# Routing three of four batches of the first expert stage inside the end of attention, with eleven of their twelve scatters left to the stage

## The chip, the cores and the metric

The kernel runs on one core of one Trainium2 chip. The metric is the device time of one execution in microseconds (us). A core has five engines that run side by side and wait for each other through semaphores: PE (TensorE, matmuls), DVE (VectorE), ACT (ScalarE), POOL (GpSimd) and SP (SyncE, which here only issues DMAs). Each engine runs its own instructions strictly in the order in which they are written.

## What is computed

The reference is a chain of four layers on `x` of shape (4, 512, 128), that is 2048 tokens of 128 features, each added to its input:

```python
x = x + _L0_attn_ref(_layernorm(x), ...)   # causal attention, 16 heads of 8, with a tanh term in the scores
x = x + _L0_ffn_ref(_layernorm(x), ...)    # 8 experts of width 352, each token to its best expert (argmax)
x = x + _L1_attn_ref(_layernorm(x), ...)   # state space scan: 256 channels, 16 states
x = x + _L1_ffn_ref(_layernorm(x), ...)    # 8 experts, the two best of each token, weighted
```

The second layer is the one whose routing is moved:

```python
routing_indices = jnp.argmax(jnp.einsum('sbh,eh->sbe', hidden_states, router_w), axis=-1)
for e in range(E):
    xe = jnp.where((routing_indices == e)[..., None], hidden_states, 0.0)
    g, u = xe @ gate_w[e].T, xe @ up_w[e].T
    out = out + jnp.where((routing_indices == e)[..., None], (silu(g) * u) @ down_w[e].T, 0.0)
```

## The kernel before

The four layers are four blocks, one after the other, and at the end of a block all engines meet. The residual stream `x_sb` stays in SBUF as 16 tiles of 128 tokens (`NT` = 16), four tiles to a batch (`TT` = 4, `B` = 4).

**Attention** (`attention`) works through 16 groups of four heads (`NG` = 4 groups for each batch), in steps `t` from -2 to 17. In step `t` the engines work on several groups at once: the row maxima of group `t + 2` (PE `maximum_unit`, L635 and L637; DVE `maximum`, L352), the scores of group `t` (PE `scores_unit`, L607 and L609, through a ring of two PSUM banks; ACT `exponential`, L493), and the product with V and the output of group `t - 1` (PE `probs_values`, L580; ACT `group_out`, L499; PE `turn_outputs`, L587; DVE `outputs`, L375 and L376). The maxima of group `t + 1` are split in three parts by five small DVE operations (`maximum_parts`, L361 to L365) at unit 1 of DVE's step; PE turns them (`turn_maxima`, L568) at unit 3 of its own, ahead of the scores of that unit, and waits for them there. When a batch is complete, `turn_heads` (L593), `outputs_turned` (L504), `project` (L600) and `residual` (L384) finish it; for the last batch that is step 17, with nothing left beside it. In steps 14 to 17 there are no maxima left to make, so DVE has little to do.

**An expert stage** (`region_ffn`, with the helper class `Regions`) first routes. For each of the four batches: DVE takes the layer norm (`stats_of` L740 and L743, `normalise` L756 and L758), with the square root on ACT (`std_of`, L751); PE turns the rows (`turn`, L772) and ACT copies them out (`turned`, L776); PE makes the logits (`logits_of`, L781); DVE picks the expert (`choose`, L789 to L800); PE counts ranks (`ranks_of`, L812 and L814); DVE works out each token's place in the sorted order (`place`, L823 to L828). Then POOL scatters every tile of 128 rows to its places in DRAM with an indirect DMA (`scatter`, L840): 16 for the first stage (tag `f0`), 32 for the second (tag `f1`, top_k = 2). Beside this, SP loads the weights of all eight experts (`weights`, L735), writes constant rows to spare tiles (`fill`, L724), and, once all places are known, pads each expert's part with eight writes of constant rows (`fill_up`, L732). POOL makes the constants (`constants`, L705 to L718): the padding rows first, all else after them, and ACT's first square root waits for all of them. SP waits for every scatter and every padding write (L914, L915), and only then loads the first sorted tile (`xs`, L921). From there a loop of 23 steps (39 in the second stage) runs the experts.

The order of each engine's work is written out by hand; DVE's order in routing is `stats` 0 and 1, `normalise` 0 and 1, `stats` 2, `choose` 0, `stats` 3, `normalise` 2, `place` 0, and so on.

Of the kernel before, what the change touches and what calls it, by code (L numbers as in the profile page):

```python
# [3 lines left out]

# [20 lines left out]
RING = 4  # L25
ROW = D + 4
# [95 lines left out]
def attention(nc, x_sb, A, packs, C):  # L122
# [7 lines left out]
    with ExitStack() as ctx:  # L130
# [4 lines left out]
        w = {n: C[n] for n in ("wq", "wk", "wv", "wo", "J")}  # L135
# [7 lines left out]
        feat, rest = sb("feat", [P, 4, S]), sb("rest", [P, 4, S])  # L143

        parts = sb("parts", [P, 4, 3, S], BF16)
# [95 lines left out]

        block = ctx.enter_context(nc.Block())
# [31 lines left out]
        def _(pool):  # L274
# [21 lines left out]
            for b in range(1, B):  # L296
# [5 lines left out]
                bias_in(b)  # L302

        @block.vector
        def _(dve):
# [15 lines left out]
            nc.vector.tensor_scalar(wqs[:], w["wq"][:], QK_SCALE, None, ALU.mult).then_inc(consts_ready, 1)  # L321
# [64 lines left out]

            for x in range(4):
# [8 lines left out]
            for t in range(FIRST, LAST + 1):  # L396
# [33 lines left out]
        def _(act):  # L430
# [81 lines left out]
            for t in range(FIRST, LAST + 1):  # L512
                jobs = pe_jobs(t)
                for u in range(ST_UNITS):
# [7 lines left out]
                    if u == 3 and 0 <= t - 1 < NQ:  # L522
                        group_out(t - 1)

        @block.tensor
        def _(pe):
# [25 lines left out]
            def keys(b):  # L552
                return mm(misc[:], w["wk"][:], xnT[:], start=True, stop=True)

            def values(b):
                for t in range(TT):
                    last = mm(misc[:, tiles[t]], xnT[:, tiles[t]], w["wv"][:], start=True, stop=True)
                return last

            def entangle(b):  # L560
                pe.wait_ge(tq_ready, b + 1)
                return mm(misc[:], w["J"][:], tanh_q[:], start=True, stop=True)
# [34 lines left out]
            def project(b):  # L597
                pe.wait_ge(*misc_read(misc_turn("OnT", b)))
                for t in range(TT):
                    last = mm(misc[:, tiles[t]], OnT[:, tiles[t]], w["wo"][:], start=True, stop=True)  # L600
# [38 lines left out]

            for job in MISC[:5]:  # L640
                side(*job)
            for t in range(FIRST, LAST + 1):
# [8 lines left out]
                for u in range(ST_UNITS):  # L651
                    for job in jobs[u]:
# [8 lines left out]

class Regions:


    def __init__(self, nc, ctx, tag, top_k, C):
# [3 lines left out]
        self.CONSTS = 7 + top_k  # L669
        self.KT = top_k * NT  # L670
        self.KB = top_k * TT
# [5 lines left out]
        self.w_all = sb("w_all", [P, E, 3 * IP])  # L677
        self.pad = sb("pad", [P, self.SPARE, ROW])
        self.rows = sb("rows", [P, B, top_k, TT, ROW])
# [3 lines left out]
        self.stats, self.mv = sb("stats", [P, B, TT, 6]), sb("mv", [P, B, TT, 2])  # L683
        self.std, self.rstd = sb("std", [P, B, TT]), sb("rstd", [P, B, TT])
        self.xnT = sb("xnT", [P, 2, S])
        self.logits, self.score = sb("logits", [P, TT, E]), sb("score", [P, TT, E])
        self.best = sb("best", [P, TT, 1])
# [1057 lines left out]
```

## Time and profile before

| what | value |
|---|---|
| time, median of three runs | 758.77 us (758.68 to 761.82) |
| the profiled execution | 760.06 us |
| its span, first to last instruction | 758.0 us |
| mean granted clock of TensorE | 0.893 |
| busy share: PE, DVE, ACT, POOL | 76%, 66%, 50%, 46% |
| attention, last residual ends | 247.4 us |
| first expert stage, first sorted tile asked for | 284.7 us |
| second expert stage, first sorted tile asked for | 649.7 us |

All times below are us from the start of the span of the profiled execution. A granted clock of 1.00 is TensorE's 2.4 GHz, 0.50 is 1.2 GHz. "Busy" leaves out waiting. A row of the timeline merges equal instructions that follow each other; the count is the number after the last x. The bracket at its end says how long the engine had been idle and what released it.

### The profile page before, as it was taken

How to read it: one execution, taken by the hardware profiler on the slowest of the kernel's cores; microseconds unless marked ns; L12 is line 12 of the kernel's file. 1: busy time of each engine (PE TensorE's matmuls, PEld its weight loads, DVE VectorE, ACT ScalarE, POOL GpSimd, SP SyncE). 2: the span in 40 equal slices, each digit the busy share in tenths (PEclk: the TensorE clock that was granted, in tenths of full speed). 3: DMA queues.
4: the chain of work that ended last, by engine and by line, in shares of the span. 5: the costliest groups of instructions: out<-in, count | busy, mean ns of one | idle time of the engine just before them, and what ended most of it. 6: DMA issues, size and time to landing. Idle time of an engine off the chain costs nothing. (4 is left out here: it accounts for less than half of the span.)

```text
span 758.0 us, 13567 instructions
## 1 busy us (share of the span) xinstructions
PE 577.6 (76%) x4426; PEld 442.5 (58%) x4426; DVE 503.9 (66%) x1025; ACT 377.0 (50%) x772; POOL 347.8 (46%) x315
## 2 busy tenths in 40 slices
PE   2288999999997518992689989989979430599990
PEld 0145555556554418991277777877867320599990
DVE  7477778687650744555389889889898781266653
ACT  2124665756565203442678777886746210244442
POOL 6204032050000362553299778777783177255551
PEclk9998999999999557995989999999999655699996
DMA  2704013040000722212231321320330622122216
GB/s 89 202 7 164 3 62 109 3 141 30 3 2 2 281 80 53 59 45 62 69 114 45 97 91 36 106 93 29 128 98 1 256 80 71 43 65 64 59 47 176
DMA packets 52265, 59.96 MB, mean 79 GB/s; under 512 B 6032, under 2 KB 39632, under 8 KB 52208
## 3 DMA queue, kind: packets, MB, share of 16 engines
q1 hardware_dynamic: 47808, 50.70, 21.3%
q0 software_dynamic: 4160, 8.37, 3.3%
q8 instruction: 29, 0.48, 0.2%
q14 instruction: 28, 0.23, 0.1%
q10 hardware_dynamic: 240, 0.20, 0.1%
HBM read 35.94 MB, written 10.51 MB: 61 GB/s over the span
## 5 line engine op out<-in xcount | busy, mean ns | idle before, releaser
L1435 POOL TENSOR_TENSOR m_inflow<-m_dx,m_b_all 128x1024 f32<-128x1024 f32 x64 | 152.2, 2405 | 55.9 <-DVE m_state L1398 22.7
L1398 DVE TENSOR_TENSOR_SCAN m_state<-m_decay,m_inflow 128x1024 f32<-128x1024 f32 x64 | 145.3, 2283 | 17.9 <-POOL m_inflow L1435 7.4
L1621 PEld LDWEIGHTS m_z<-pack_later_f,m_state 128*128 128x128 f32 x1024 | 125.5, 195 | 39.1 <-issue 25.2
L1621 PE MATMUL m_z<-pack_later_f,m_state 128*128 128x128 f32 x1024 | 128.3, 280 | 11.8 <-DVE x_sb L1387 6.5
L352 DVE TENSOR_REDUCE a_row_max<-a_mx 128x2 f32<-128x256 f32 (+3 forms) x128 | 102.4, 820 | 47.4 <-PE a_mx L637 47.0
L493 ACT ACTIVATE a_probs<-a_st 128x512 f32<-128x512 f32 x160 | 91.8, 596 | 69.8 <-PE a_st L609 67.7
L1552 ACT ACTIVATE m_decay<-m_rate,m_a_neg 128x511 f32<-128x511 f32 x128 | 83.4, 693 | 21.5 <-DVE m_state L1398 21.2
L635 PE MATMUL a_mx<-a_KA,a_QA 96*128 96x128 bf16 (+3 forms) x256 | 67.4, 317 | 16.7 <-DMA a_QA<-a_parts 12.5
L607 PE MATMUL a_st<-a_QA,a_KA 99*128 99x512 bf16 (+3 forms) x256 | 66.4, 305 | 7.3 <-ACT a_probs L493 7.1
L1006 DVE TENSOR_TENSOR f_hid<-f_sg,f_p_u 128x384 f32<-128x384 f32 x62 | 34.4, 554 | 55.8 <-PE f_p_u L1167 55.7
L1115 POOL DMA_INDIRECT f1r_pair_y<-f_y,f_pair x39 | 39.8, 1021 | 40.0 <-ACT f_y L1073 38.9
L1167 PE MATMUL f_p_g<-f_xsT,f_w_now 128*128 128x128 f32 x372 | 55.9, 289 | 0.0
L236 POOL TENSOR_TENSOR a_rest<-a_feat,a_parts 128x512 f32<-128x512 f32 x12 | 14.4, 1199 | 88.5 <-DVE a_parts L342 88.5
L1156 PE MATMUL f_p_turn<-pack_first_f,f_xs 128*128 128x128 f32 x62 | 17.7, 285 | 48.1 <-DMA f_xs<-f1r_sorted_x 32.5
L637 PE MATMUL a_mx<-pack_first_bf 128*128 128x128 bf16 x256 | 53.9, 230 | 0.0
L1167 PE MATMUL f_p_u<-f_xsT,f_w_now 128*128 128x128 f32 x372 | 53.5, 282 | 0.0
L1176 PE MATMUL f_p_y<-f_w_now,f_hid 128*128 128x128 f32 x372 | 51.8, 276 | 0.9 <-ACT f_y L1073 0.9
L1167 PEld LDWEIGHTS f_p_g<-f_xsT,f_w_now 128*128 128x128 f32 x372 | 49.0, 201 | 0.7
L1061 ACT COPY f_xsT<-f_p_turn 128x128 f32<-128x128 f32 x62 | 16.4, 265 | 65.7 <-PE f_p_turn L1156 65.1
L1167 PEld LDWEIGHTS f_p_u<-f_xsT,f_w_now 128*128 128x128 f32 x372 | 48.5, 199 | 0.0
L609 PE MATMUL a_st<-pack_first_bf 128*128 128x128 bf16 x256 | 48.1, 222 | 0.0
L635 PEld LDWEIGHTS a_mx<-a_KA,a_QA 96*128 96x128 bf16 x256 | 26.2, 102 | 37.0 <-DMA a_QA<-a_parts 12.8
(240 smaller groups left out, 1047.0 us busy)
## 6 DMA issues: line engine op xcount, KB each, us to landing
m_b_all<-m_b_kept SPq DMA_DIRECT2D x64, 256.0 KB, 3.1
a_QA<-a_parts SPq DMA_DIRECT2D x44, 128.0 KB
a_KA<-a_parts SPq DMA_DIRECT2D x44, 128.0 KB
f0r_w_all<-in_f_w SPq DMA_DIRECT2D x8, 576.0 KB, 8.0
f1r_w_all<-in_f_w SPq DMA_DIRECT2D x8, 576.0 KB, 8.2
f_xs<-f1r_sorted_x SPq DMA_DIRECT2D x39, 66.0 KB, 1.9
f_back<-f1r_pair_y SPq DMA_DIRECT2D x8, 256.0 KB, 4.9
f_xs<-f0r_sorted_x SPq DMA_DIRECT2D x23, 66.0 KB, 1.9
```

Of the source, the lines that this page charges most:

```text
L352: nc.vector.reduce_max(row_max[:, q % 2, r, 2 * p:2 * p + 2], mx[:, m % 2, :, 0:P * (r + 1)], AX_X).then_inc(mx_read, 1)
L493: nc.scalar.activation(dst, src, ACT.Exp).then_inc(exp_done, 1)
L607: mm(out, KA[0:ROWS + 3, b % 2, h, j * P:(j + 1) * P], QA[0:ROWS + 3, b % 2, h, j * P:S], start=True, stop=False)
L609: return mm(out[:, 0:P], ident_b[:], mask_k[:], start=False, stop=True)
L635: mm(mx[:, m % 2, a, 0:P * (r + 1)], QA[0:ROWS, b % 2, h, tiles[r]], KA[0:ROWS, b % 2, h, 0:P * (r + 1)], start=True, stop=False)
L637: last = mm(mx[:, m % 2, a, tiles[r]], ident_b[:], mask_q[:], start=False, stop=True)
L1167: last = mm(to[:, k, c:c + P], w_now[:, r, w0 + c:w0 + c + P], xsT[:, k, :], start=True, stop=True)
L1176: last = mm(p_y[:], hid[:, r % 2, c:c + P], w_now[:, r, 2 * IP + c:2 * IP + c + P], start=(c == 0), stop=(c == IP - P))
L1398: nc.vector.tensor_tensor_scan(state[:, i % 3, :, :].rearrange("p h t -> p (h t)"), decay[:, i % 2, :, :].rearrange("p h t -> p (h t)"), i ...
L1435: nc.gpsimd.tensor_tensor(inflow[:, k, :, :], dx[:, b % 2, :, :], b_all[:, k, :] .rearrange("p (o t) -> p o t", o=1) .broadcast_to([P, HAL ...
L1552: last = nc.scalar.activation(decay[:, i % 2, half, 1:], rate[:, b % 2, half, 1:], ACT.Exp, scale=a_neg[:, half, n:n + 1])
L1621: last = mm(z[:, i % 2, t * P:(t + 1) * P], state[:, i % 3, half, t * P:(t + 1) * P], w_out[:, half, :], start=(half == 0), stop=(half == ...
```

## The change

The constants, buffers and semaphores of `Regions` are split, so that a part of the tokens (a `Work`: its first tile, its number of tiles, its own small buffers) can be routed anywhere. The first expert stage now has two of them: tiles 0 to 11 (batches 0 to 2) as one piece inside attention, and tiles 12 to 15 in the stage. The buffers of the first piece are carved out of attention's own `feat`, `rest` and `parts`, which are free once the last batch is stacked, and its results are written to attention's four `mx` banks, free once the last maximum is read.

```diff
+            pool.wait_ge(later_in, 32)
+            R.constants(pool)
+            pool.wait_ge(lo_ready, 4 * B)
+            R.row_constants(pool, w)
+            for v in early:
+                R.scatter(pool, w, v)
...
+            def host(t, i):
+                if (t, i) == (LAST - 3, 0):
+                    dve.wait_ge(*misc_read(misc_turn("out", w.n // TT - 1)))
+                    dve.wait_ge(stacked, all_stacked)
+                    dve.wait_ge(lo_ready, 4 * B)
+                    R.stats_of(dve, w, x_sb, link)
+                    R.rstd_by_newton(dve, w, link)
+                if (t, i) == (LAST - 3, 6):
+                    R.normalise(dve, w, x_sb)
+                if (t, i) == (LAST - 1, 0):
+                    for n in range(w.n // TT):
+                        dve.wait_ge(R.turns, n + 1)
+                        nc.vector.tensor_copy(w.xnT[:, n * S:(n + 1) * S], free_banks[:, n * S:(n + 1) * S]
+                                              ).then_inc(R.xnT_ready, 1)
+                if (t, i) == (LAST - 1, 3):
+                    dve.wait_ge(later_in, 32)
+                    dve.wait_ge(R.logits, w.n // TT)
+                    R.choose(dve, w, routed, link)
+                if (t, i) == (LAST - 1, 6):
+                    R.place(dve, w, ranked, link, False)
...
                 for i in range(MX_UNITS):
+                    host(t, i)
                     if t + 2 < NQ:
                         maximum(t + 2, i)
                     if i == 1 and 0 <= t + 1 < NQ:
...
+            R.sqrt_table(act)
...
+            def host(t, u):
+                for n, at in enumerate(((LAST - 1, 0), (LAST - 1, 0), (LAST - 1, 1))):
+                    if (t, u) == at:
+                        pe.wait_ge(mx_read, MX_UNITS * NQ)
+                        R.turn(pe, w, free_banks, TT * n, TT * (n + 1))
+                for n, at in enumerate(((LAST - 1, 3), (LAST - 1, 4), (LAST - 1, 5))):
+                    if (t, u) == at:
+                        pe.wait_ge(later_in, 32)
+                        pe.wait_ge(R.xnT_ready, n + 1)
+                        R.logits_of(pe, w, routed, TT * n, TT * (n + 1))
+                if (t, u) == (LAST - 1, 8):
+                    pe.wait_ge(R.logits_read, 1)
+                    R.ranks_of(pe, w, ranked)
```

`LAST` is 17, and `early` is `range(EARLY)` with `EARLY` = 1, one scatter. The first `host` is DVE's, the second PE's; each is called at the head of every unit of a step. `sqrt_table` stands behind ACT's last step. The square root of the first piece is made on DVE, with four rounds of Newton's method on 128x12 tiles:

```diff
+    def rstd_by_newton(self, dve, w, link):
+        nc, var, y, t = self.nc, w.std, w.rstd, w.pos_f
+        dve.wait_ge(self.mv_ready, w.first + w.n)
+        link(nc.vector.tensor_scalar(var[:], w.mv[:, :, 1], EPS, None, ALU.add))
+        link(nc.vector.tensor_scalar(w.pos[:], var[:].bitcast(U32), 1, None, ALU.logical_shift_right))
+        link(nc.vector.tensor_copy(t[:], w.pos[:]))
+        link(nc.vector.tensor_scalar(y[:].bitcast(U32), t[:], -1.0, float(0x5f3759df), ALU.mult, ALU.add))
+        link(nc.vector.tensor_scalar(var[:], var[:], -0.5, None, ALU.mult))
+        for _ in range(4):
+            link(nc.vector.tensor_tensor(t[:], y[:], y[:], ALU.mult))
+            link(nc.vector.tensor_tensor(t[:], t[:], var[:], ALU.mult))
+            link(nc.vector.scalar_tensor_tensor(out=y[:], in0=t[:], scalar=1.5, in1=y[:], op0=ALU.add, op1=ALU.mult))
```

The expert stage, both times it is called (`waiting` is the eleven scatters in the first stage and empty in the second; `own` is the last batch in the first stage and all four in the second):

```diff
-            R.fill(sp)
             for e in range(E):
                 R.weights(sp, A, e)
-            R.fill_up(sp)
+            R.fill(sp, works)
+            R.fill_up(sp, works)
...
-            R.constants(pool)
-            for b in range(B):
-                for v in range(R.KB):
-                    R.scatter(pool, b, v)
+            for w, v in waiting:
+                R.scatter(pool, w, v)
+            if not hosted:
+                R.constants(pool)
+            for w in own:
+                R.row_constants(pool, w)
+            R.pad_constants(pool, works)
+            for w in own:
+                for v in range(w.KB):
+                    R.scatter(pool, w, v)
...
-            R.stats_of(dve, 2, x_sb, link)
-            choose(0)
-            R.stats_of(dve, 3, x_sb, link)
-            R.normalise(dve, 2, x_sb, link)
-            place(0)
...
+            for w, nxt in zip(own, own[2:] + [None, None]):
+                if nxt is not None:
+                    R.stats_of(dve, nxt, x_sb, link)
+                choose(w)
+                if nxt is not None:
+                    normalise(nxt)
+                place(w)
```

`constants` is now four small operations (two memsets, `first`, `base`), and ACT's square root and its table wait for these four alone. The padding rows are made in `pad_constants`, and `fill` waits for it. ACT's order in the second stage puts `std` of batch 2 ahead of `again` of batch 1.

## Rows read from the trace of the kernel before

**Rows 1.** Window, attention's step 14: start:end, length, busy PE, PEld, DVE, ACT, POOL, clock, DMA.

```profile
220.00:230.00 10.00, 8.00 (x77) 3.80 (x74) 2.66 (x9) 7.30 (x14) 0.00 (x0) 1.00 0.01 3
```

**Rows 2.** Timeline of DVE, steps 13 to 14: start, length, engine, line, operation.

```profile
221.27 0.18 DVE L361 TENSOR_SCALAR a_max_rest<-a_row_max 128x16 f32<-128x16 f32 x1
...
222.11 0.17 DVE L365 TENSOR_TENSOR a_max_parts<-a_max_rest,a_max_parts 128x16 bf16<-128x16 f32 x1
```

**Rows 3.** Timeline of PE, step 14.

```profile
224.14 0.39 PE L568 MATMUL a_misc<-pack_first_bf,a_max_parts 128*12 128x128 bf16 x4
```

**Rows 4.** Timeline of DVE, the layer norm's statistics of four tiles.

```profile
247.76 0.87 DVE L740 BATCH_NORM_STATS2 f0r_stats<-x_sb 128x6 f32<-128x128 f32 x4 [0.32 <-PEq L130]
248.66 0.38 DVE L743 BATCH_NORM_AGGREGATE f0r_mv<-f0r_stats 128x2 f32<-128x6 f32 x4
```

**Rows 5.** Timeline of PE, after a pause in the scan stage.

```profile
379.28 2.07 PE L1621 MATMUL m_z<-pack_later_f,m_state 128*128 128x128 f32 x8 [5.36 <-DVE m_state L1398]
```

**Rows 6.** Windows within that pause and after it, columns as in rows 1.

```profile
377.00:378.00 1.00, 0.00 (x0) 0.00 (x0) 1.00 (x1) 0.04 (x1) 1.00 (x1) 0.84 0.06 23
384.00:385.00 1.00, 1.00 (x6) 0.50 (x6) 1.00 (x5) 0.26 (x1) 1.00 (x1) 0.75 0.12 23
```

**Rows 7.** Timeline of PE and DVE, attention's last chain.

```profile
238.65 2.36 PE L580 MATMUL a_pv<-a_probs,a_V 128*32 128x512 f32 x32 [0.69 <-ACT a_probs L493]
243.21 0.63 PE L593 MATMUL a_misc<-pack_first_f,a_O 128*128 128x128 f32 x4 [0.77 <-DVE a_O L376]
244.65 2.05 PE L600 MATMUL a_misc<-pack_first_f,a_OnT 128*128 128x128 f32 x8 [0.82 <-ACT a_OnT L504]
246.74 0.69 DVE L384 TENSOR_TENSOR x_sb<-a_misc,x_sb 128x512 f32<-128x512 f32 x1 [3.68 <-PE a_misc L600]
```

**Rows 8.** Timeline of PE: L600 at full clock, eight tiles' logits at half.

```profile
215.68 1.16 PE L600 MATMUL a_misc<-pack_first_f,a_OnT 128*128 128x128 f32 x8
254.88 3.54 PEld L781 LDWEIGHTS f_p_g<-pack_later_f,f0r_xnT 128*128 128x128 f32 x16
```

**Rows 9.** Timeline of DVE, one linked operation of routing at 32 and at 64 columns.

```profile
270.54 0.19 DVE L796 TENSOR_TENSOR f0r_score<-f0r_score,pack_later_f 128x32 f32<-128x32 f32 x1
605.16 0.23 DVE L825 TENSOR_TENSOR f1r_place<-f1r_place,f1r_onehot 128x64 f32<-128x64 f32 x1
```

**Rows 10.** Timeline of POOL, first expert stage (of 16 scatters the first, third and last).

```profile
247.72 1.75 POOL L705 MEMSET f0r_pad<- 128x1980 f32 x1 [81.47 <-POOLq L130]
250.03 0.27 POOL L712 TENSOR_SCALAR f0r_rows<-pack_later_f 128x16 uint32<-128x16 f32 x1
261.94 1.12 POOL L840 DMA_INDIRECT f0r_sorted_x<-f0r_rows,f0r_pos  x1 [10.83 <-DVE f0r_pos L827]
...
264.65 0.98 POOL L840 DMA_INDIRECT f0r_sorted_x<-f0r_rows,f0r_pos  x1 [0.30 <-issue]
...
281.14 0.96 POOL L840 DMA_INDIRECT f0r_sorted_x<-f0r_rows,f0r_pos  x1 [0.31 <-issue]
```

**Rows 11.** Timeline of SP, first expert stage.

```profile
249.88 0.40 SPq L724 DMA_DIRECT2D f0r_sorted_x<-f0r_pad  x1
274.19 8.13 SPq L732 DMA_DIRECT2D f0r_sorted_x<-f0r_pad  x8
284.71 4.83 SPq L921 DMA_DIRECT2D f_xs<-f0r_sorted_x  x5
```

**Rows 12.** Waits of SP, 240 to 300: who waited for whom, us, times, longest.

```profile
SPq L915 <- DMA f0r_sorted_x<-f0r_pad: 1.6, 1, 1.6
```

**Rows 13.** Window while the expert weights are loaded, columns as in rows 1.

```profile
251.00:262.00 11.00, 6.71 (x33) 5.88 (x33) 8.10 (x44) 2.24 (x7) 0.17 (x2) 0.50 0.99 360
```

**Rows 14.** Timeline of DVE and POOL, second expert stage (32 scatters follow the last row).

```profile
594.24 0.18 DVE L756 RECIPROCAL f1r_rstd<-f1r_std 128x4 f32<-128x4 f32 x1 [1.61 <-ACT f1r_std L751]
602.50 0.86 DVE L740 BATCH_NORM_STATS2 f1r_stats<-x_sb 128x6 f32<-128x128 f32 x4
606.14 1.07 POOL L840 DMA_INDIRECT f1r_sorted_x<-f1r_rows,f1r_pos  x1 [12.36 <-DVE f1r_pos L827]
```

More of the change, by code:

```diff
@@ L25 @@
 RING = 4
+EARLY = 1
 ROW = D + 4
@@ L119, in layer_norm_stats, with attention @@
     return mv, rstd, stats_of, std_of, rstd_of
-def attention(nc, x_sb, A, packs, C):
+def attention(nc, x_sb, A, packs, C, feat, rest, parts, R, w, early):
     with ExitStack() as ctx:
@@ L785, in choose, with turn @@
-    def choose(self, dve, b, bank, link):
-        nc, logits, score = self.nc, self.logits, self.score
-        onehot, onehot_b = self.onehot[:, b, :, :, :], self.onehot_b[:, b, :, :, :]
-        link(nc.vector.tensor_copy(logits[:], bank[:, 0:TT * E].rearrange("p (t e) -> p t e", e=E)))
+            act.wait_ge(self.xn_ready, w.index + 1)
+            self.nc.scalar.copy(w.rows[:, 1, :, 0:D], w.rows[:, 0, :, 0:D]).then_inc(self.again_ready, 1)
+    def turn(self, pe, w, out, t0, t1):
+        pe.wait_ge(self.xn_ready, w.index + 1)
+        for t in range(t0, t1):
+            last = self.nc.tensor.transpose(out[:, t * P:(t + 1) * P], w.rows[:, 0, t, 0:D], self.ident[:])
+        last.then_inc(self.turns, 1)
@@ L790, in choose, with logits_of @@
+    def logits_of(self, pe, w, out, t0, t1):
+        for t in range(t0, t1):
+            last = self.nc.tensor.matmul(out[:, t * E:(t + 1) * E], w.xnT[:, t * P:(t + 1) * P], self.wr[:],
+                                         start=True, stop=True)
+        last.then_inc(self.logits, 1)
+    def choose(self, dve, w, bank, link):
+        nc, logits, score = self.nc, w.logits, w.score
+        link(nc.vector.tensor_copy(logits[:], bank[:, 0:w.n * E].rearrange("p (t e) -> p t e", e=E)))
         dve.sem_inc(self.logits_read, 1)
-        across = lambda a: a.broadcast_to([P, TT, E])
+        across = lambda a: a.broadcast_to([P, w.n, E])
@@ L853, in region_ffn @@
+def region_ffn(nc, x_sb, A, R, hosted, waiting, out):
+    tag, top_k = R.tag, R.top_k
     with ExitStack() as ctx:
@@ L856, in region_ffn @@
         ps = lambda name, shape: ctx.enter_context(nc.psum_tensor(f"{tag}_{name}", shape, F32))
-        R = Regions(nc, ctx, tag, top_k, C)
+        R.buffers(ctx)
+        works = list(hosted)
+        done = sum(w.n for w in hosted)
+        for first in range(done, NT, TT):
+            p = len(works)
+            works.append(Work(p, first, TT, top_k, lambda name, shape, dt=F32: sb(f"{name}{p}", shape, dt)))
+        own = works[len(hosted):]
         KT, NS = R.KT, R.NS
@@ L891, in region_ffn, with turned_before @@
         x_done = sem("x_done")
+        def turned_before(w):
+            return sum(-(-other.n // TT) for other in works[:w.index])
         def run_steps(eng, step):
```

345 lines of the change are left out of this document (181 added, 164 removed).

## The prediction

> **What bounds the kernel now.** I read the windows first, then the timeline of each engine around the two seams, then the waits of SP. Over the whole run PE is the busiest engine, but that says nothing here: the change touches attention's last 27 us and the routing of both expert stages, and each has its own limit. In step 14 of attention (220 to 230) DVE is busy 2.66 us of 10, while PE and ACT hand each other work at 8.00 and 7.30 [rows 1]; PE does what is written next, at the full clock. From 238.65 on, a chain with nothing beside it ends attention at 247.43 [rows 7]. In the first expert stage the reader is to see POOL: 16 scatters from 261.94 to 282.10, one every (281.14 - 261.94) / 15 = 1.28 us [rows 10]. Beside it SP starts its eight padding writes at 274.19 and ends at 282.32, and the wait that ends last before the first sorted tile at 284.71 is for the landing of a padding write, not of a scatter [rows 11, 12]. So POOL's queue and SP's padding end within 0.2 us of each other, and from attention's end to the first tile it takes 284.71 - 247.43 = 37.28 us. In the second stage 32 scatters follow each other from 606.14, and everything behind them moves with the first [rows 14].
>
> **What is late in attention.** (1) DVE. The new work stands at unit 0 of its step 14, ahead of the split of group 15's maxima at unit 1. Before, that split starts at 221.27, right behind the last maximum, and ends at 222.11 + 0.17 = 222.28 [rows 2]; PE turns it at 224.14, with 1.9 us to spare [rows 3]. Ahead of it now: statistics of 12 tiles, 3 x 0.87 + 3 x 0.38 = 3.75 us [rows 4]; and 5 + 4 x 3 = 17 linked operations on 128x12, each by the cadence of linked 128x16 ones, (222.11 - 221.27) / 4 = 0.21 us [rows 2], so 3.6. Together 7.3: the split ends at 229.6, and PE stands at the turn from about 224.1 to 229.65. Behind the turn in PE's queue are the scores of unit 3 and all that follows, and ACT has at most two score banks to work off. So nothing hides it: **+5.5 us** (5 to 6).
>
> (2) The clock. That is a new pause of PE of 5.4 us in a stretch that ran at full clock. The nearest row is a pause of 5.36 us in the scan stage: the clock falls inside it (0.84 at 377 to 378) and is back only in 384 to 385, some 5 us after PE resumed at 379.28 [rows 5, 6]. So from 229.7 to about 235 PE runs at 1.2 GHz. Matmul work takes 2.05 for 1.16 us there [rows 7, 8]. Laying out scores 3 to 9, the turn and the transposes at twice their issue time, PE then limits and ACT waits: step 15 begins 7.9 us later than before rather than 5.6. **+2.3 us** (0, if the clock holds, to 4). The Trainium skill ("TensorE: Matmul & The Clock Gate", "What's actually happening") says that activity releases the throttle and that idleness brings it back; it agrees with these rows. Leaving this term out would give 2.3 us less.
>
> (3) Twelve transposes of the rows go ahead of the last product with V. Four tiles take 0.63 us with the drain of the last [rows 7]; the issue of one is about 0.11 us, so 1.3 us for twelve, of which PE spent 0.69 waiting for ACT anyway [rows 7]: **+0.6 us** (0 to 1.3). DVE's three copies of 512 columns (about 0.7 each, by its 0.69 for a 512-column read of PSUM [rows 7]) end inside the 2.36 us of that product.
>
> (4) The tail. Between the product and the last head transpose now stand 12 logits, `choose` and the ranks. The logits of eight tiles take 3.54 us of weight loads at half clock [rows 8]; twelve at full clock take 3.54 x 12 / 8 / 2 = 2.65. `choose` is seven linked operations on 96 columns: 0.19 us at 32 and 0.23 at 64 [rows 9] make 0.26 and 0.03 between them, 7 x 0.29 = 2.05, and some 0.2 to start and for the extra semaphore. DVE's `outputs` of group 15 is queued behind it (0.6 us), and PE's transpose of the heads waits for that. PE's tokens and, after the hot rows, its ranks (13 short bf16 matmuls, an estimate of 0.6 us) fit into the gap. From the product's end to L593 it is then 2.65 + 2.25 + 0.7 = 5.6 us, against 243.21 - 241.01 = 2.20 before [rows 7]: +3.4. After that only `place` (about 1.2 us) stands on DVE while ACT and PE work. The last projection may keep the full clock, since PE has been dense until then: 1.16 for 2.05 [rows 7, 8]. I take half of that back: **+3.0 us** (2.5 to 3.5). POOL's one early scatter and ACT's table load end before the residual does.
>
> Sum for attention: 5.5 + 2.3 + 0.6 + 3.0 = **+11.4 us**; it ends at about 258.8.
>
> **What the first expert stage gains.** Count from attention's end. The first of eleven waiting scatters starts at 0.6; eleven at 1.28 put the end of the last at 0.6 + 10 x 1.28 + 0.96 = 14.4, and 0.3 more since they now run while the weights are loaded (the DMA engines are busy 0.99 of that stretch [rows 13], and the scatter in it took 1.12 instead of 0.96 [rows 10]). The batch left over is routed beside them: one batch of four tiles took about 14 us from the block's start to its first scatter with another batch beside it [rows 10]. Behind the scatters on POOL stand the row constants (0.4, below 0.27 for one [rows 10] and a memset) and then the padding rows: 247.72 to SP's `fill` at 249.88 is 2.16 us [rows 10, 11]. So `fill` is issued at 17.3, takes 0.40, and the first padding write follows after its register load, 0.7 us ((8.13 - 0.40) / 7 = 1.10 from write to write, less 0.40 of issue) [rows 11]: 18.4. The eight writes take 8.13, to 26.5, and the step from their end to the first sorted tile was 284.71 - 282.32 = 2.39: **28.9 instead of 37.3, -8.4 us**. POOL's own four scatters end at 17.3 + 5.1 = 22.4 and hide behind SP. What took the place of POOL's queue is thus the padding, which was spread beside the scatters and now starts only when eleven of them are through. Bounds: -7 (scatters 0.1 slower each) to -9.
>
> One rule of the Trainium skill speaks against putting scatters beside DVE's work ("SBUF — State Buffer", "Who interferes with whom"): in some modes DVE and GpSimd lock each other out of a shared port for a whole instruction. The scatter beside DVE's normalising, at 264.65, took 0.98, the last one 0.96 [rows 10]; by these the rule is worth some 0.02 us a scatter, which the 0.3 above covers. It returns below.
>
> **What the second expert stage gains.** ACT's first square root no longer waits for all constants: DVE idled 1.61 us before L756 for it [rows 14], and four short operations end before the table load does. And the statistics of batch 3, 1.2 us between 602.50 and the next reciprocal (0.87 and 0.38, overlapped [rows 4, 14]), now come after `place` of batch 0. The rest of POOL's constants are made long before the first scatter. ACT's changed order delays only the logits of batch 1, which have 1.4 us to spare. So the first scatter starts at 603.3 for 606.14: **-2.8 us** (2 to 3), all of it on the path, since 32 scatters at about 1.28 us follow, and DVE feeds eight of them with each batch in less than their 10 us.
>
> **The sum:** 11.4 - 8.4 - 2.8 = +0.2 us on the profiled execution's own 760.06 us (758.0 of span and 2.06 around it), so 760.3. That execution is 1.3 us above the median of the runs (758.77); on the median it is **759.0 us**. What a measurement of this kernel can tell from no change is about 0.5%, 3.8 us: 755.0 to 762.6.
>
> **Rivals.**
> The routing in attention is nearly free (faster). If ACT, not PE's turn, limits steps 14 and 15, the 5.5 and the 2.3 fall away: 759.0 - 7.8 = 751.2. For it: ACT is busy 7.30 of 10 us there [rows 1]. Against: exponentials need scores, and scores stand behind the turn. A lesser form is that the clock holds and the tail is hidden: 759.0 - 2.3 - 2 = 754.7. Together 0.16.
> The clock stays low (slower). If PE, half as fast and with gaps, doesn't come back to 2.4 GHz before attention ends, step 15's PE work (some 3 us of issue beyond what ACT covers, an estimate from 8.00 busy of 10 [rows 1]) and the 2.65 us of logits double: +5.7, 764.7. It decides at about 235 us of the old scale. For it: PE waits on ACT and DVE in between. Against: the nearest row came back after some 5 us [rows 6]. 0.12.
> The scatters are starved (slower). Eleven scatters meet 4.7 MB of weights at a DMA share of 0.99 [rows 13]. If POOL has to wait for descriptors or for the port, each takes up to 1.0 us more and `fill` comes 11 us late; half of it gives 764.5. For it: 1.12 for 0.96 us at 261.94 [rows 10]. Against: the third, beside the same load, took 0.98. By the skill's port rule the lock would hold for DVE's routing of the last batch, at most 3 us of it: 762. Together 0.07.
> The change doesn't do what it says, that is, the places of the first piece come too late and the stage waits for them: nothing in the code's order allows it but a long DVE queue. The early scatter would show it. 0.02, at 762.
>
> **How the numbers follow.** Forecast with its bounds 0.63; the faster rival 0.16, of which half ends below 755.0; the slower ones 0.21, of which three quarters end above 762.6. With the forecast's own tails (0.05 on each side): faster by over 0.5% 0.14, within 0.5% 0.66, slower 0.20. The range that leaves out 2 in 10 reaches into both rivals: 754.5 to 763.5.
>
> **What would show it.** Right, if L568 of group 15 waits about 5.5 us for DVE's L365, the clock falls to 0.50 near 228 and is back within some 6 us of 229.6, the last residual of attention ends 10 to 13 us later, eleven scatters run without a wait from the stage's start, the padding rows follow them, the first sorted tile is asked for 28 to 30 us after attention's end behind a padding write, and in the second stage L756 starts right behind the statistics of two batches, and the first scatter 2.8 us sooner after the stage's start. Wrong, if PE has other work ready during the turn's wait, if SP's eight writes don't end last, or if the scatters lose their 1.28 us cadence.

## The result, and the profile after

The changed kernel takes 763.72 us, the median of seven runs (762.4 to 766.34). The kernel before took 761.44 in the seven runs beside them (758.68 to 763.0). The two medians are 2.3 us apart; the ratio of all the runs is 1.0052, with an interval of [1.0029, 1.0075], so the change costs between 2 and 6 us. The forecast was 759.0 us, from 754.5 to 763.5, and the median lies just beyond that range. Of the 4.7 us between forecast and median, 2.7 are the baseline, which was 758.77 when the forecast was made. The baseline's median moved between 758.8 and 761.4 us from one group of runs to the next, so the experiments below are compared by their ratio to the kernel before, run beside them. The profiled execution took 762.4 us, 2.3 more than that of before, with a span of 760.6 for 758.0.

Line numbers have moved: L602 is the turn of the maxima (L568 before), L614 the product with V (L580), L627 the turn of the heads (L593), L634 the last projection (L600), L834 the statistics (L740), L950 a scatter (L840), L1041 the read of sorted tiles (L921), L1035 SP's wait ahead of it (L915), L818 and L826 the constant rows and the padding writes (L724, L732), L872 the normalising (L758), L885 the turn of the rows (L772) and L890 the logits (L781). In a run whose edit adds or removes lines they are off by a few.

The timeline of DVE and then of PE, through attention's last steps (start, length, engine, line, operation, idle time before it):

```profile
221.56 2.41 DVE L834 BATCH_NORM_STATS2 a_parts<-x_sb 128x6 f32<-128x128 f32 x12
...
229.27 0.17 DVE L375 TENSOR_TENSOR a_max_parts<-a_max_rest,a_max_parts 128x16 bf16<-128x16 f32 x1
```

```profile
221.82 2.36 PE L614 MATMUL a_pv<-a_probs,a_V 128*32 128x512 f32 x32
...
229.59 0.59 PE L602 MATMUL a_misc<-pack_first_bf,a_max_parts 128*12 128x128 bf16 x4 [4.97 <-DVE a_max_parts L375]
...
238.09 4.21 PE L614 MATMUL a_pv<-a_probs,a_V 128*32 128x512 f32 x32
...
247.17 1.48 PE L885 MATMUL a_mx<-pack_first_f,a_feat 128*128 128x128 f32 x12
248.57 2.36 PE L614 MATMUL a_pv<-a_probs,a_V 128*32 128x512 f32 x32
...
256.62 1.09 PE L627 MATMUL a_misc<-pack_first_f,a_O 128*128 128x128 f32 x4
...
258.53 2.04 PE L634 MATMUL a_misc<-pack_first_f,a_OnT 128*128 128x128 f32 x8 [0.82 <-ACT a_OnT L537]
```

The turn comes at 229.59 for 224.14 [rows 3], after a wait of 4.97 us for DVE's split. Behind it the product with V takes 4.21 us for 2.36. The windows say why (columns as in rows 1, the clock third from the end):

```profile
224.60:229.60 5.00, 0.03 (x2) 0.04 (x2) 4.09 (x27) 0.60 (x1) 0.00 (x0) 0.86 0.00 0
229.60:241.90 12.30, 11.40 (x64) 5.23 (x68) 3.62 (x14) 6.09 (x11) 0.00 (x0) 0.50 0.00 1
...
255.00:256.00 1.00, 0.02 (x1) 0.05 (x2) 0.90 (x5) 0.00 (x0) 0.00 (x0) 0.76 0.03 8
256.00:257.00 1.00, 1.00 (x15) 1.00 (x16) 0.55 (x3) 0.00 (x0) 0.00 (x0) 0.50 0.00 0
```

PE is idle for 5 us, and for the 12.3 us after that it is 11.40 us busy at 1.2 GHz. From 242 on the clock is 1.00. It falls again in the tail, in 255 to 256, where PE waits for DVE's `choose`, and stays at 0.50, so that the projection takes 2.04 us as before.

The two stages, by POOL and then SP in the first stage, and DVE and then POOL in the second:

```profile
262.33 0.98 POOL L950 DMA_INDIRECT f0r_sorted_x<-a_feat,a_parts  x1 [3.07 <-POOLq L133]
```

```profile
278.48 0.41 SPq L818 DMA_DIRECT2D f0r_sorted_x<-f0r_pad  x1
279.93 8.51 SPq L826 DMA_DIRECT2D f0r_sorted_x<-f0r_pad  x8
290.50 4.83 SPq L1041 DMA_DIRECT2D f_xs<-f0r_sorted_x  x5
```

```profile
594.43 0.87 DVE L834 BATCH_NORM_STATS2 f_stats<-x_sb 128x6 f32<-128x128 f32 x4 [0.32 <-PEq L1322]
...
596.99 2.53 DVE L872 TENSOR_SCALAR f_rows<-x_sb,f_mv,f_rstd 128x128 f32<-128x128 f32 x4
...
597.62 1.75 POOL L810 MEMSET f1r_pad<- 128x1980 f32 x1
608.92 1.07 POOL L950 DMA_INDIRECT f1r_sorted_x<-f_rows,f_pos  x1 [9.17 <-DVE f_pos L937]
```

The padding writes of the first stage start only at 279.93 (274.19 before [rows 11]), and the last thing that SP waits for ahead of the first sorted tile is the landing of one of them:

```profile
SPq L1035 <- DMA f0r_sorted_x<-f0r_pad: 1.2, 1, 1.2
```

Where the time went, in span (attention's last residual ends at 261.30 for 247.43 [rows 7]):

| stretch | before | after | change | forecast |
|---|---|---|---|---|
| up to the product with V at 221.8 | 221.41 | 221.82 | +0.4 | 0 |
| from there to the turn | 2.73 | 7.77 | +5.04 | +5.5 |
| turn to the last product with V | 14.51 | 18.98 | +4.47 | +2.9 |
| its end to the last residual's end | 6.42 | 10.37 | +3.95 | +3.0 |
| attention's end to the first sorted tile | 37.28 | 29.20 | -8.08 | -8.4 |
| to the second stage's start | 305.46 | 303.93 | -1.53 | 0 |
| its start to the first scatter | 15.97 | 14.49 | -1.48 | -2.8 |
| to the end | 151.86 | 151.68 | -0.2 | 0 |

The stretch from the turn to the last product takes 15.07 us in e1 and in e2 below, where the transposes stand too and the clock holds. So 0.56 of its 4.47 us are the transposes, and the other 3.91 are the clock. The 1.53 in the middle comes from a stretch that the change leaves alone. In the twelve kernels of the experiments it took 304.0 to 306.7 us, so it is variation.

### The profile page after: what moved, and what is told of

Same layout as the page of the kernel before. It is cut to its first block and busy times, and to the rows that moved or that the text cites. A ratio compares the mean times of both kernels' runs of the same rounds, so it can differ in the third digit from the quotient of the medians.

```text
span 760.6 us, 13549 instructions
## 1 busy us (share of the span) xinstructions
PE 575.7 (76%) x4424; PEld 439.0 (58%) x4424; DVE 505.9 (67%) x1021; ACT 375.0 (49%) x766; POOL 349.0 (46%) x326
## 5 line engine op out<-in xcount | busy, mean ns | idle before, releaser
L641 PE MATMUL a_st<-a_QA,a_KA 99*128 99x512 bf16 (+3 forms) x256 | 68.7, 314 | 6.4 <-ACT a_probs L526 6.2
L950 POOL DMA_INDIRECT f0r_sorted_x<-a_feat,a_parts x12 | 11.7, 975 | 96.2 <-DVE a_parts L937 90.1
```

Source lines behind the costliest of these rows:

```text
L641: mm(out, KA[0:ROWS + 3, b % 2, h, j * P:(j + 1) * P], QA[0:ROWS + 3, b % 2, h, j * P:S], start=True, stop=False)
```

## The experiments

Each run is the changed kernel with the edit shown (e8 to e12 combine edits), and its ratio is to the kernel before.

**Is it one pause and the clock behind it?** Three kernels share attention's work and differ in what PE meets at the turn. In e1 the hosted work goes behind the split:

```diff
-                if (t, i) == (LAST - 3, 0):
+                if (t, i) == (LAST - 3, 2):
```

> One edit to the changed kernel: the statistics and Newton rounds of the first piece move on DVE from unit 0 to unit 2 of step 14, behind the split of group 15's maxima. In the changed kernel PE waited 5.0 us at the turn of these maxima (L602), and its clock then stayed at 0.50 from 229 to 242, by which time group 15's scores had lost 3.9 us more. Theory (the wait costs its length and the low clock the rest): no pause at the turn, clock 1.00 until attention's last chain, attention ends 8.9 us sooner, at about 252.4; the time falls by 8.9 us against the changed kernel, to a ratio of about 0.994 against the kernel before. Rival (ACT limits these steps, the low clock is free): 5.0 us, ratio 0.999. Rival (DVE's work only moves its delay on to the outputs of group 13 and 14): under 3 us.

Measured 753.38 us, ratio 0.9933 [0.9908, 0.9959]. PE of e1:

```profile
219.88 2.36 PE L614 MATMUL a_pv<-a_probs,a_V 128*32 128x512 f32 x32
222.61 0.39 PE L602 MATMUL a_misc<-pack_first_bf,a_max_parts 128*12 128x128 bf16 x4
...
229.05 2.36 PE L614 MATMUL a_pv<-a_probs,a_V 128*32 128x512 f32 x32
...
237.68 2.36 PE L614 MATMUL a_pv<-a_probs,a_V 128*32 128x512 f32 x32
...
247.55 2.04 PE L634 MATMUL a_misc<-pack_first_f,a_OnT 128*128 128x128 f32 x8 [0.82 <-ACT a_OnT L537]
```

No wait at the turn, and every product at full clock. From 219.88 to the residual's end (250.32) it takes 30.4 us for 39.5 in the changed kernel: 5.0 and 3.9 together. What e1 still takes more than the kernel before (26.0 there) is the tail's 3.9 and the transposes. One number in the source gave back more than the whole change had cost.

e2 leaves the wait and fills it: twenty matmuls whose result nobody reads stand ahead of the turn.

```diff
+                if (t, u) == (LAST - 3, 3):
+                    pe.wait_ge(mx_read, MX_UNITS * NQ)
+                    for _ in range(20):
+                        mm(mx[:, 0, 0, :], QA[0:ROWS, 1, 12, 0:P], KA[0:ROWS, 1, 12, :], start=True, stop=True)
```

> The changed kernel with 20 added matmuls of 96 rows by 512 columns on PE (bf16, into a bank that is overwritten later; they leave nothing in the result) just ahead of the turn of group 15's maxima. They take about 4.4 us, so PE is busy during the wait of 5.0 us, and the wait itself stays. Theory (the low clock is a cost of its own): clock stays at 1.00 through the step, L602 starts at the same time as in the changed kernel (229.6), and attention ends 3.9 us sooner, ratio about 1.000. Rival (the low clock costs nothing, the shift after L602 has another cause): attention ends as late as in the changed kernel, ratio 1.005. Rival (the added work is too long and lengthens the wait): L602 later than 229.8.

Measured 759.15 us, 0.9991 [0.9973, 1.0009]. PE of e2:

```profile
228.61 0.38 PE L602 MATMUL a_misc<-pack_first_bf,a_max_parts 128*12 128x128 bf16 x4 [0.66 <-DVE a_max_parts L375]
...
235.04 2.36 PE L614 MATMUL a_pv<-a_probs,a_V 128*32 128x512 f32 x32
```

The turn is as late as ever (7.78 us behind the product at 220.83), but the next product follows 6.43 us behind it, as before, and at full clock. From 220.83 to the residual's end (256.41) it is 35.6 us: 3.9 us less, by idle time replaced with useless work. So the clock's share is shown by itself. (Behind the residual this execution lost 0.7 us again; the cause is under "The tail".)

e3 moves only the Newton rounds behind the split and leaves the statistics ahead of it:

```diff
+                if (t, i) == (LAST - 3, 2):
                     R.rstd_by_newton(dve, w, link)
```

> The changed kernel with only the Newton rounds (17 small operations, 3.5 us) moved behind the split of group 15's maxima; the statistics (3.4 us) stay ahead of it. The split then ends at about 225.9 and the turn waits about 1.4 us. Theory (a short wait costs its length and the clock holds): L602 at about 226.0, clock 1.00, attention ends 3.5 + 3.9 = 7.4 us sooner, ratio about 0.996. Rival (the clock falls after a short wait as well): 3.5 us, ratio 1.001.

Measured 758.62 us, 0.9996 [0.9979, 1.0013]. PE and the windows of e3:

```profile
225.68 0.38 PE L603 MATMUL a_misc<-pack_first_bf,a_max_parts 128*12 128x128 bf16 x4 [1.33 <-DVE a_max_parts L375]
...
233.67 4.49 PE L615 MATMUL a_pv<-a_probs,a_V 128*32 128x512 f32 x32
```

```profile
224.00:225.00 1.00, 0.35 (x4) 0.16 (x2) 0.93 (x13) 0.60 (x1) 0.00 (x0) 1.00 0.00 0
225.00:226.00 1.00, 0.32 (x5) 0.24 (x5) 0.86 (x6) 0.00 (x0) 0.00 (x0) 1.00 0.00 0
...
228.00:229.00 1.00, 0.38 (x1) 0.13 (x2) 0.76 (x5) 1.00 (x3) 0.00 (x0) 0.53 0.00 1
229.00:230.00 1.00, 1.00 (x7) 0.92 (x6) 0.00 (x0) 0.65 (x2) 0.00 (x0) 0.50 0.03 11
```

Here my theory fell. I had expected a wait of 1.3 us to leave the clock alone. It was lost all the same, and the gain in attention was that of the shorter wait (35.7 us from 221.55, so 3.8). Ahead of the fall PE had waited for the split (1.33 us) and, behind the turn, for ACT (0.35 and 0.97 us before two scores). The two waits for ACT also stand in e1 (0.25 and 0.98 us) and in the kernel before (0.25 and 0.97), and there the clock held; what e3 adds to them is the 1.33. That it is these waits together that bring the clock down is argued from three executions, not shown.

**Is hosting worth it at all?** e6 hosts nothing: both stages keep only their new order.

```diff
             def host(t, i):
+                return
...
-            region_ffn(nc, x_sb, A, R, [w], [(w, v) for v in range(EARLY, w.KB)], None)
+            region_ffn(nc, x_sb, A, R, [], [], None)
```

> The changed kernel with nothing of the expert stage in attention: all four batches are routed in the stage, in its new order (small constants first, padding rows after them, statistics of batch 3 behind the places of batch 0). This is the second part of the change alone. Theory: attention ends as in the kernel before (247.4). Both expert stages then start their first scatter sooner after the stage's start than before: the second by 1.5 us, as in the changed kernel (14.5 instead of 16.0), the first by 1.5 as well (12.7 instead of 14.2), since DVE's first normalising there too meets POOL's write of the padding rows and is held for some 1.6 us. Sum -3.0 us against the kernel before, ratio about 0.996. Rival (the new order gives its full 2.8 us in the first stage): -4.3. Rival (the first stage gains nothing): -1.5, ratio 0.998.

Measured 757.6 us, 0.9976 [0.9966, 0.9986]: 1.8 us faster (1.1 to 2.6) where 3.0 had been expected, nearer to the rival of 1.5. In the trace the two parts are both there. The second stage's first scatter comes 14.47 us after its start (605.15 - 590.68), the 1.5 us of the changed kernel without its attention, and from attention's end to the first sorted tile it takes 36.03 for 37.28, 1.25 less. Attention, the same code as before, was 0.9 us shorter in this execution, because the last projection ran at full clock (1.13 us for 2.05 [rows 7]). So the hosting as written costs more than it saves (1.0052 against 0.9976). By e1, whose 0.9933 [0.9908, 0.9959] lies below e6's interval, that is its place and not the idea.

**Padding.** e5 puts the first stage's padding rows ahead of the waiting scatters.

```diff
+            R.pad_constants(pool, works)
             for w, v in waiting:
                 R.scatter(pool, w, v)
...
-            R.pad_constants(pool, works)
```

> The changed kernel with one block of POOL's queue moved in the first expert stage: row constants and padding rows (2.6 us) ahead of the eleven waiting scatters rather than behind them. Theory (the stage is limited by SP's constant-row write and its eight padding writes, which start only when POOL's padding rows are made, 17 us in): those writes start about 10 to 12 us in, when all places are known, and end beside the scatters; the first sorted tile waits for a scatter, 24.6 us after attention's end instead of 29.2; -4.6 us, ratio about 0.999. Rival (the end of the scatters' landing or the weights limit it anyway): under 1 us.

Measured 758.9 us, 0.9981 [0.9968, 0.9995]. SP of e5, and its wait ahead of the first tile:

```profile
267.75 0.49 SPq L818 DMA_DIRECT2D f0r_sorted_x<-f0r_pad  x1
274.61 9.33 SPq L826 DMA_DIRECT2D f0r_sorted_x<-f0r_pad  x8
287.76 10.66 SPq L1041 DMA_DIRECT2D f_xs<-f0r_sorted_x  x8
```

```profile
SPq L1035 <- DMA f0r_sorted_x<-f_rows,f_pos: 3.0, 1, 3.0
```

The wait is now for a scatter, and the first tile is read 24.45 us after attention's end (263.31) for 29.20. So what ended last in the changed kernel was indeed the padding behind eleven scatters.

e4 holds the second stage's padding rows until DVE has normalised two batches:

```diff
+            if not hosted:
+                pool.wait_ge(R.xn_ready, 2)
             R.pad_constants(pool, works)
```

> The changed kernel with one wait more on POOL in the second expert stage: the padding rows (a memset of 1.75 us) are written only when DVE has normalised batches 0 and 1. In the changed kernel one of DVE's normalising operations took 1.95 us there instead of 0.34, and ended when that memset ended. Theory (the two engines lock each other out, which took back 1.4 of the 2.8 us forecast): all normalising operations take 0.34 to 0.35 us, the first scatter starts 13.0 us after the stage's first statistics instead of 14.5, ratio 1.0052 - 0.0019 = 1.003. Rival (the long operation has another cause): one of 1.9 us remains and the time is unchanged, ratio 1.005.

Measured 763.91 us, 1.0060 [1.0045, 1.0076]: no gain in the time. In its profiled execution (757.34 us, 5.4 below the next of its runs) the step itself is there. POOL of e4:

```profile
595.70 1.75 POOL L810 MEMSET f1r_pad<- 128x1980 f32 x1 [1.71 <-DVE f_rows L872]
```

The first scatter follows 13.06 us after the stage's start for 14.49, and all eight normalising operations take 0.34 to 0.35 us. The statistics that now run beside the same memset keep their 0.27 us. The whole span is 5.1 us shorter than the changed kernel's: beside these 1.4, 1.8 lie ahead of everything that the change touches, and 2.2 in attention, where the same wait at the turn was followed by another clock. Windows of e4:

```profile
228.00:229.00 1.00, 1.00 (x9) 0.63 (x7) 0.00 (x0) 0.00 (x0) 0.00 (x0) 0.50 0.00 0
...
234.00:235.00 1.00, 0.95 (x6) 0.52 (x6) 1.00 (x5) 0.68 (x3) 0.00 (x0) 0.59 0.00 0
235.00:236.00 1.00, 0.65 (x8) 0.17 (x10) 1.00 (x5) 1.00 (x2) 0.00 (x0) 1.00 0.00 0
```

It was back by 235, not at 242, and attention was 2.2 us shorter (37.3 for 39.5 from the product at 220.05). The edit of e4 does not touch attention, so executions of the same code differ by more than e4 is worth. e12 was made to get rid of that: it is e9 (below, with e1's place for the hosted work) less e4's edit.

```diff
-            if not hosted:
-                pool.wait_ge(R.xn_ready, 2)
```

> e9 without e4's edit: in the second expert stage the padding rows are again filled as soon as GpSimd gets there, beside VectorE's normalising. In e4's profiled run that edit shortened the stretch from the second stage's start to its first scatter by 1.43 us (13.06 for 14.49), but its median did not show it, and there the return of the clock in attention varied between runs by 2 us. Here the split of the maxima comes first, the clock keeps up and this variation should be gone. Theory (the 1.4 us are on the path): e12 takes 1.4 us more than e9, a ratio to before 0.002 higher. Rival (given back behind the first scatter): e12 and e9 are equal within 0.0005.

Measured 751.96 us, 0.9886 [0.9852, 0.9919], against 751.79 and 0.9883 of e9: equal by the medians, though the intervals would hide 1.4 us. The traces, one of each, show half of it given back. The first scatter comes 13.05 us after the stage's start in e9 and 14.46 in e12. From the first read of a sorted tile to the first product with the hidden rows it is then 8.21 us in e9 and 7.49 in e12. First e9, then e12:

```profile
645.53 1.49 PE L1289 MATMUL f_p_g<-f_xsT,f_w_now 128*128 128x128 f32 x6
646.81 1.14 PE L1289 MATMUL f_p_u<-f_xsT,f_w_now 128*128 128x128 f32 x6
```

```profile
646.42 0.95 PE L1287 MATMUL f_p_g<-f_xsT,f_w_now 128*128 128x128 f32 x6
647.21 0.83 PE L1287 MATMUL f_p_u<-f_xsT,f_w_now 128*128 128x128 f32 x6
```

A group of six takes 1.49 us at half clock and 0.83 at full. In e9 the third group is still at half clock and the fourth in part; in e12 the third already changes over. The four kernels with e4's edit all have 8.2 to 8.3 us here (e4, e8, e9, e11), the changed kernel 7.45 and the others without that edit 7.4 to 7.7; but the kernel before has 8.28 as well. So the difference between the kernels with and without e4's edit is there in every trace; that the earlier start is what brings the longer half-speed time is argued.

**The tail.** e7 takes `choose`, the last logits, the ranks and the places off the path to the heads' turn and puts them beside the last projection:

```diff
-                for n, at in enumerate(((LAST - 1, 3), (LAST - 1, 4), (LAST - 1, 5))):
+                for n, at in enumerate(((LAST - 1, 3), (LAST - 1, 4), (LAST - 1, 8))):
...
-                if (t, u) == (LAST - 1, 8):
+                if (t, u) == (LAST, 6):
...
-                if (t, i) == (LAST - 1, 3):
+                if (t, i) == (LAST - 1, 6):
...
-                if (t, i) == (LAST - 1, 6):
+                if (t, i) == (LAST, 5):
```

> The changed kernel with attention's tail in another order: logits of tiles 8 to 11 behind the turn of group 15's output, DVE's outputs of group 15 ahead of the choice of experts, PE's ranks behind the last projection, the places behind the last residual. Theory (the 3.5 us between the last product with V and the turn of the heads are logits and choice standing ahead of the outputs): the turn of the heads starts about 3.4 us after the product's end instead of 5.7, but ranks and places now end the block, so attention ends only about 1.1 us sooner, ratio about 1.004. Rival (the places cost at the end what the chain gains): no change, ratio 1.005.

Measured 764.53 us, 1.0064 [1.0048, 1.0080]: not faster. The residual does end 3.0 us sooner (7.4 us after the last product with V for 10.4), but the stage starts later. DVE and POOL of e7:

```profile
256.49 0.69 DVE L394 TENSOR_TENSOR x_sb<-a_misc,x_sb 128x512 f32<-128x512 f32 x1 [1.34 <-PE a_misc L634]
...
261.60 0.87 DVE L834 BATCH_NORM_STATS2 f_stats<-x_sb 128x6 f32<-128x128 f32 x4 [3.38 <-PEq L133]
```

```profile
258.46 1.13 POOL L950 DMA_INDIRECT f0r_sorted_x<-a_feat,a_parts  x1 [91.24 <-DVE a_parts L937]
...
262.31 0.98 POOL L950 DMA_INDIRECT f0r_sorted_x<-a_feat,a_parts  x1 [2.72 <-POOLq L133]
```

All is done at 259.59 with the early scatter, yet the stage begins 2.0 us later, and DVE idles 3.38. By the time, the rival's figure came true (no change); its reason did not. e10 is e7 without an early scatter:

```diff
-EARLY = 1
+EARLY = 0
```

> e7 with no scatter issued within attention at all: all twelve of the three batches' scatters are left to the stage. In e7 attention's last output ended at 257.18 us and its last place at about 258.2, the early scatter ran 258.46 to 259.59, and the stage began only at 261.57. Theory (what attention's end waits for in e7 is the early scatter with some 2 us behind it): the stage begins at about 258.5 by e7's scale, 3.1 us earlier, so some 8.7 us after the last A.V product rather than 11.8; one more scatter stands in the stage's queue (+1.26), so the time falls by 1.8 to 3 us from e7's, to 1.003 of before. Rival (the wait at the end is for something else, the places or the change of block itself): the stage still begins 11 us or more after the last A.V product and the time is 1.006 to 1.008, as one scatter more stands behind it.

Measured 762.08 us, 1.0028 [1.0012, 1.0044], as the theory gave. DVE of e10:

```profile
258.26 0.15 DVE L938 TENSOR_TENSOR f0r_base<-f0r_base,a_mx 128x8 f32<-128x8 f32 x1
258.74 0.87 DVE L834 BATCH_NORM_STATS2 f_stats<-x_sb 128x6 f32<-128x128 f32 x4 [0.32 <-PEq L133]
```

The stage starts 0.33 us behind the last place, and 8.72 us after the last product with V for 11.78. So attention's end waits for the scatter with 2 us behind it. Most of these 2 us are the scatter's way to DRAM. From its issue to its landing it took 2.4 us in e7, 2.5 in e8 and 3.5 in e2, and the stage's first statistics start 3.14, 3.24 and 4.22 us after the issue, 0.7 us behind the landing each time. A fixed delay behind POOL's instruction would have given e2 the same as e7. DVE of e2:

```profile
255.72 0.69 DVE L394 TENSOR_TENSOR x_sb<-a_misc,x_sb 128x512 f32<-128x512 f32 x1 [2.71 <-PE a_misc L634]
257.47 0.87 DVE L838 BATCH_NORM_STATS2 f_stats<-x_sb 128x6 f32<-128x128 f32 x4 [1.06 <-PEq L133]
```

In the changed kernel the scatter's instruction ended at 259.27, and with its landing it came level with the residual (261.30): two ends on one point, and e7 moved only one.

**All together.** e8 has the edits of e1, e4, e5 and e7; e9 leaves out e7's; e11 is e8 with `EARLY = 0`. Their edits are those shown above.

> The changed kernel with the edits of the runs e1, e4, e5 and e7 together: DVE's hosted work behind the split, the padding rows of the second stage behind the first two normalisings, padding rows ahead of the waiting scatters in the first stage, the other order in the tail. If the four costs are separate, their sum is -8.9 - 1.4 - 4.6 - 1.1 = -16 us against the changed kernel and -12 against the kernel before, ratio about 0.984. Rival (they overlap, above all the tail's order with the clock): -12 against the changed kernel, ratio 0.989.

Measured 750.62 us, 0.9877 [0.9855, 0.9900]: short of the 0.984 expected and near the rival's 0.989, but not for the rival's reason. The four edits, each by the ratio that it measured alone (-0.0119, +0.0008, -0.0071, +0.0012 against the changed kernel's 1.0052), add up to 0.9882. So no overlap is needed to explain the shortfall: two of them, e4's and e7's, are worth less than I had expected.

> The edits of e1, e4 and e5 together (statistics and Newton rounds behind the split of the maxima, the padding rows of the second stage behind its normalising, the padding rows of the first stage ahead of its waiting scatters), with the transposes, logits and ranks of the tail where the change has them. In e8, which has these three and e7's order of the tail as well, the first expert stage began 2.0 us after the early scatter had ended, and that scatter was late because e7 puts the places behind the last projection. Theory (the end of attention waits for the early scatter, so e7's order only moves the wait): attention ends some 1 us earlier than in e8 by the same start of the last values' matmuls, 10.7 us from the last A.V product's end to the next stage's start as in the changed kernel against 11.8 with e7's order, and the time is 0.986 of before. Rival (e7's order of the tail was worth its 2.5 us of PE and e9 loses it): 0.991.

Measured 751.79 us, 0.9883 [0.9856, 0.9909]. That lies between theory and rival and decides nothing. The trace has the 10.70 us from product to stage that the theory gave. But its last scatter took 3.6 us from issue to landing, for 2.3 in e8, so the first read of a sorted tile comes 3.39 us behind that scatter's end, for 2.14 in e8 and 2.13 in e12.

> e8 with no scatter issued within attention: the four edits of e1, e4, e5 and e7, and all twelve scatters in the stage. By the same theory as for e10 the stage begins some 3 us earlier than in e8 and its twelfth scatter costs 1.26 us ahead of the first read of the sorted rows: 0.985 of before where e8 had 0.988, and about level with e9. Rival: no earlier start, 0.989.

Measured 748.75 us, 0.9853 [0.9828, 0.9878], as expected: the lowest of all, though its interval overlaps those of e8, e9 and e12. By the ratios it is 11 us faster than the kernel before and 15 faster than the changed one. Its stage starts 9.2 us after the last product, and its first tile is read at 276.75 for 290.50.

## Why the prediction was wrong

The forecast was +0.2 us, a balance of costs in attention and gains in the two stages. The steps themselves took place. The balance failed by the sizes of three terms: the clock (1.6 us more than forecast), the second stage's gain (1.3 less) and the tail (0.95 more). The baseline's 2.7 us had a part in the number as well: on 758.77 the ratio gives 762.7 us, inside the range. That doesn't make the forecast of no change right, since the interval begins at 1.0029.

- **Step 1, the stall**: right. 5.04 us for 5.5, and e1 takes it away. The statistics of 12 tiles took 3.35 us (221.56 to 224.91) for the 3.75 forecast, the 17 linked operations 0.206 us each for 0.21.
- **Step 2, the clock**: this is the step that failed most. "So from 229.7 to about 235 PE runs at 1.2 GHz", for which I put +2.3 us. It ran so until 241.9, and the term measured 3.9 (e2 without it: 3.9 less). I took the return from one pause in the scan stage [rows 5, 6], as if its 5 us held anywhere. e4's profiled run shows what I had assumed, a return by 235, behind the same wait; even there the term was 1.7 (37.3 us for e2's 35.6), and the half-speed time lasted 7.0 us after PE resumed. The rival "clock stays low" had the right mechanism for the products and a wrong end: the clock came back at 242 and the twelve transposes and the logits ran at full speed, so the price was 3.9 and not 2.3 + 5.7. The Trainium skill ("TensorE: Matmul & The Clock Gate", "What's actually happening") has activity release the throttle. These rows agree only in that the clock came back while PE worked: it took 12.3 us from PE's return here and 7.0 in e4.
- **Step 3, the transposes**: right, 0.56 for 0.6.
- **Step 4, the tail**: the work was sized rightly (5.69 us from the product to the heads' turn for 5.6 forecast), but I had given back half of 0.9 us for a projection at full clock. The clock was at 0.50 from 256 on: the projection took 2.04, and the heads' turn 1.09 for 0.63 [rows 7]. PE had been dense only until its wait for `choose`, and the clock fell in that wait. So the tail cost +3.95 for +3.0.
- **First stage**: right, -8.08 for -8.4, by the mechanism forecast: SP's padding behind eleven scatters, as its waits say (1.2 us at L1035 for a padding write) and e5 shows (-4.75). The rival of starved scatters is out: the eleven follow each other every 1.27 us.
- **Second stage**: half of it, -1.48 for -2.8. ACT's square root was on time, but the earlier normalising now met POOL's padding rows, a term that the sum left out. Two of DVE's normalising operations took 1.95 and 1.75 us, one overlapping the other, where the other six took 0.34, and both ended within 0.15 us of the end of POOL's memset (599.37). The eight by shortest, median and longest, in ns:

```profile
L872 DVE TENSOR_SCALAR f_rows<-x_sb,f_mv,f_rstd x8: 340/344/1945, 597.0 to 600.4; 128x128 f32<-128x128 f32 x8
```

e4 brought the 1.43 back. For the first stage I had weighed a rule of the Trainium skill on the port that DVE and GpSimd share ("SBUF — State Buffer", "Who interferes with whom"): in some modes one of the two is blocked for a whole instruction of the other. Here the trace agrees with it, by the 1.95 us beside a memset of 1.75. I hadn't asked which of POOL's operations comes to lie beside DVE's once DVE is faster.
- The sum by the corrected terms: 5.04 + 3.91 + 0.56 + 3.95 - 8.08 - 1.48 = +3.9 us. That lies within the 2.2 to 5.7 us of the ratio's interval. The medians give 2.3, and the profiled span 2.6, which is the 3.9 and what lies in its other stretches (0.4 - 1.53 - 0.2).

## What to carry to other kernels

Work that is hosted in another stage goes behind whatever that stage's busiest engine waits for: two units later, the same instructions cost 9 us less. A stall of TensorE at full clock may cost more than its length: here 5.0 us of stall brought 3.9 us at half speed behind it, in one execution 1.7, and a stall of 1.3 us brought it too. And before moving work off the end of a block, look for what else ends there: an asynchronous transfer issued late may hold the block's end at the same point.

## What had not been expected of the hardware

- The next block begins some 2 us behind POOL's last indirect DMA instruction (2.0 us in e7, 2.1 in e8, 3.1 in e2), where it begins 0.3 behind DVE's last instruction. It goes with the landing of the transfer, 0.7 us behind it in all three.
- The clock returned 7.0 us after TensorE resumed in one execution (227.83 to 234.8, e4) and 12.3 us after in another, behind the same pause (4.98 and 4.97 us). In e3 it fell although PE's longest wait ahead of the fall was 1.33 us.
- A 128x128 fp32 normalising operation of DVE (0.34 us) took 1.95 us beside POOL's 1.75 us memset; the layer norm's statistics (0.27 us each) were not slowed beside the same memset in e4.
